# Early gathers and finer last pieces in the expert stage of an attention and mixture-of-experts kernel

## The chip, the cores and the metric

The kernel runs on one core of a Trainium2 chip. The metric is the device time of one execution in microseconds (us). The kernel before took 372.62 us (median of three runs, 371.12 to 372.86).

## The reference, cut to what matters

A post-norm transformer layer on x of shape (2, 1024, 128), all float32: 16-head attention with a relative bias added behind the softmax and a layer norm of its own, a residual and a layer norm, then a feed-forward part of eight experts, a residual and a last layer norm.

```python
logits = xf @ Wr.T                                  # xf: 2048 x 128
topk_vals, topk_idx = jax.lax.top_k(logits, 2)
w = softmax(topk_vals)
sort_idx = argsort(topk_idx.reshape(-1))            # 4096 rows, sorted by expert
rev = sort_idx // 2
perm = xf[rev]
chunks = perm.reshape(8, 512, 128)                  # equal chunks, not by expert
h = gelu(einsum('ecd,edf->ecf', chunks, W1), approximate=False)
eo = einsum('ecf,efd->ecd', h, W2).reshape(4096, 128)
out = zeros.at[rev].add(eo * sw[:, None])
x = _layernorm(x + out)
```

## The kernel before, in words

**Up to the routing.** Attention runs in five iterations of 4, 4, 4, 2 and 2 tiles of 128 tokens for each group of heads. ScalarE takes the exponentials (L656), TensorE makes scores and value products (L736, L747), VectorE norms. The router's logits, top 2 and ranks follow each iteration. GpSimd (POOL in the profile) scatters each token's row with its destination and weight (130 floats, `ROWF`) into `by_rank` in HBM (L549). Some rows at the borders of experts are mended by a last small scatter (L557), which must have landed before anything is gathered.

**The eight chunks.** Chunk c is 512 rows, as 128 partitions by four tiles t of 128 (`BLOCK` is 4). For each chunk:

- GpSimd gathers the rows from `by_rank` into one of three buffers `xg` (L565, `AHEAD` is 3).
- TensorE turns them in four transposes into a bank of PSUM (`turn_rows`, L944), and VectorE copies them to `xg_t` (`copy_rows`, L1393).
- GpSimd takes the destinations and the weights out of the gathered rows into two small tiles (`take_meta`, L572 and L573), says so with `meta_taken`, and gathers chunk c + 3 into the buffer that is now free.
- TensorE makes the first product in four matmuls of 512 columns, one for each quarter f of the 512 hidden units (`first_product`, L953). ScalarE applies GELU to each (L679).
- TensorE makes the second product, four matmuls of 128 columns for each tile t (`second_product`, L958), and raises `chunk_done` once for the chunk.
- VectorE multiplies each tile by its weights (`weigh_y`, L1396), and raises `y_ready` once for the chunk.
- GpSimd scatters the four tiles into `by_slot` in HBM (L580), one indirect DMA each.

The last chunk differs: its four tiles have a count of `chunk_done` and of `y_ready` each.

Nothing schedules this: the order on each engine is as written. TensorE is a chunk ahead with the first product, and turns the rows of chunk c + 2 between the first product of c + 1 and the second product of c. GpSimd does `take_meta(c + 1)` and its gather ahead of the four scatters of chunk c. The sync engine (SP) loads W1 and W2 for each chunk (L431, L434).

**The end.** TensorE copies the residual rows through matmuls with the identity into PSUM (L1016). When all 32 scatters have landed, SP loads `by_slot` back in four DMAs (L440), and TensorE, which has waited for the same, first runs 12 matmuls of 512 columns whose result is not used (`keep_clock_up`, L695), and then adds the loaded rows to the residual in PSUM (L1028), for each quarter of the tokens. VectorE takes the statistics of each quarter (L1189 to L1195), GpSimd the inverse root (L601), ScalarE norms (L684), SP stores (L447). `keep_clock_up` is also called ahead of the ranks of the last iteration (L934) and ahead of the first chunk.

Of the kernel before, what the change touches and what calls it, by code (L numbers as in the profile page):

```python
# [16 lines left out]
P = 128  # L17
# [10 lines left out]
FC = FF // P  # L28

# [33 lines left out]
AHEAD = 3  # L63
# [35 lines left out]
def build(nc, x_rows, x_t, w_qkv_t, bias_toeplitz, bias_last, gamma, beta, wr_t, w1, w2, out):  # L99
    ctx = ExitStack()  # L100
    with ctx:
# [104 lines left out]
        meta_w = sb("meta_w", [P, NE, BLOCK])  # L206
        xg = [sb(f"xg{i}", [P, 4, ROWF]) for i in range(AHEAD)]
# [10 lines left out]
        y_g = [xt_sb[:, (2 + i) * CHUNK:(3 + i) * CHUNK].rearrange("p (t d) -> p t d", d=E) for i in range(2)]  # L218
        h_t = [probs[:, FC * i:FC * i + FC, :] for i in range(2)]
# [79 lines left out]
        gathered = [sem(f"gathered{i}") for i in range(AHEAD)]  # L299
# [19 lines left out]
        meta_taken = sem("meta_taken")  # L319
# [10 lines left out]
        LAST_SLOTS = [SLOTS[0], SLOTS[1], SLOTS[4], SLOTS[5]]  # L330
# [43 lines left out]
        def _(sp):  # L374
# [48 lines left out]
            for c in range(NE):  # L423
                if c == 2:

                    sp.wait_ge(rows_sent, 2 * LAST_TOKENS * 16)
                    sp.dma_start(heads_old[:], by_rank.rearrange("(e r) d -> e r d", e=NE)[:, 0:TAIL, :]
                                 ).then_inc(heads_loaded, 16)
                if c >= 2:
                    sp.wait_ge(hidden_ready, (c - 1) * FC)  # L430
                sp.dma_start(w1_g[c % 2], w1[c]).then_inc(w1_loaded[c % 2], 16)  # L431
                if c >= 2:
                    sp.wait_ge(chunk_done, c - 1)
                sp.dma_start(w2_g[c % 2], w2[c].rearrange("(c f) d -> f c d", f=P)).then_inc(w2_loaded[c % 2], 16)  # L434
# [18 lines left out]
        def _(pool):  # L453
# [47 lines left out]
            step(nc.gpsimd.memset(xg[0][:], 0.0))  # L501
# [13 lines left out]
            pool.dma_start(fill, xg[0][:].rearrange("p t n -> p (t n)").unsqueeze(1).broadcast_to([P, NE * NR // (4 * P), 4 * ROWF])  # L515
# [48 lines left out]
            def gather(c):  # L564
                pool.indirect_dma_start(out=xg[c % AHEAD][:].rearrange("p t n -> p (t n)"), out_offset=None, in_=by_rank,  # L565
                                        in_offset=bass.IndirectOffsetOnAxis(ap=slot_row[:, c:c + 1], axis=0)
                                        ).then_inc(gathered[c % AHEAD], 16)

            def take_meta(c):
                pool.wait_ge(xg_turned, c + 1)  # L570
                settle(pool)
                nc.gpsimd.tensor_copy(meta_to[:, c].unsqueeze(2), xg[c % AHEAD][:, :, TO:TO + 1])  # L572
                own(nc.gpsimd.tensor_copy(meta_w[:, c].unsqueeze(2), xg[c % AHEAD][:, :, WEIGHT:WEIGHT + 1]))  # L573
                pool.sem_inc(meta_taken, 1)
                if c + AHEAD < NE:
                    gather(c + AHEAD)
# [16 lines left out]
            for t in range(BLOCK):  # L593
                pool.wait_ge(y_ready, NE + t)
                settle(pool)
                scatter(NE - 1, [t])
# [8 lines left out]
        def _(act):  # L605
# [70 lines left out]
            for c in range(NE):  # L676
                for f in range(FC):
                    act.wait_ge(hidden_ready, c * FC + f + 1)
                    nc.scalar.activation(h_t[c % 2][:, f, :], SLOTS[f], ACT.Gelu).then_inc(gelu_done, 1)  # L679

# [9 lines left out]
        def _(pe):  # L690
# [243 lines left out]
            keep_clock_up(5)  # L934
# [6 lines left out]
            def turn_rows(c):  # L941
                pe.wait_ge(gathered[c % AHEAD], 16 * (c // AHEAD + 1))
                for t in range(BLOCK):
                    last = nc.tensor.transpose(bank[:, c % 2, t * P:(t + 1) * P], xg[c % AHEAD][:, t, 0:E], ident[:])  # L944
# [44 lines left out]
            def second_products(c):  # L989
                pe.wait_ge(w2_loaded[c % 2], 16 * (c // 2 + 1))  # L990
                pe.wait_ge(gelu_done, (c + 1) * FC)
                if c >= 2:
                    pe.wait_ge(y_ready, c - 1)
                for t in range(BLOCK):
                    last = second_product(c, SLOTS[4 + c % 2], t)
                last.then_inc(chunk_done, 1)
# [17 lines left out]
            pe.wait_ge(y_ready, NE - 1 + BLOCK)  # L1014
# [4 lines left out]
            keep_clock_up(12, SLOTS[7])  # L1019
# [14 lines left out]
        def _(dve):  # L1034
# [360 lines left out]
            def weigh_y(c, slot, t):  # L1395
                return nc.vector.tensor_scalar(y_g[c % 2][:, t, :], slot[:, t * P:(t + 1) * P], meta_w[:, c, t:t + 1],  # L1396
                                               None, ALU.mult)
# [3 lines left out]
            for c in range(NE):  # L1401
                if c + 2 < NE:
                    copy_rows(c + 2)
                dve.wait_ge(meta_taken, c + 1)
                dve.wait_ge(chunk_done, c + 1)
                if c >= 2:
                    dve.wait_ge(slots_sent[c % 2], c // 2 * BLOCK * 16)
                if c + 1 < NE:
                    for t in range(BLOCK):
                        ins = weigh_y(c, SLOTS[4 + c % 2], t)  # L1410
                    ins.then_inc(y_ready, 1)
            for t in range(BLOCK):
                dve.wait_ge(chunk_done, NE + t)
                weigh_y(NE - 1, LAST_SLOTS[t], t).then_inc(y_ready, 1)

# [53 lines left out]
```

## Time and profile before

| | |
|---|---|
| median of three runs | 372.62 us |
| the profiled execution, its own time | 374.44 us |
| its span in the profile | 372.7 us |
| mean granted TensorE clock, share of full | 0.96 |
| TensorE busy | 339.5 us (91%) |
| ScalarE busy | 271.5 us (73%) |
| VectorE busy | 133.4 us (36%) |
| GpSimd busy | 111.6 us (30%) |
| `keep_clock_up` ahead of the combining, L695 | 351.38 to 356.28 us |

The profile shows one execution. The span is the time between its first and last instruction, and some 1.7 us lie around it. Starts are counted from the span's start. A DMA issued by GpSimd appears as a GpSimd instruction of about 1 us in which GpSimd writes the descriptors, and the transfer goes on after it.

### The profile page before, as it was taken

What the parts mean: (1) busy time and instruction counts of PE and PEld (TensorE: products, weight loads), DVE (VectorE), ACT (ScalarE), POOL (GpSimd) and SP (SyncE); (2) the same over time, 40 slices, a digit from 0 to 9 for tenths busy, and PEclk for the clock granted to TensorE, in tenths of its full rate; (3) what the DMA queues carried; (4) which work ended last, traced back from release to release, by engine and by line L of the source; (5) the groups of instructions that cost most, each with busy time, mean ns of one, the idle gap of its engine ahead of it and who ended that gap; (6) DMA issues with size and microseconds to landing.
All of it is one profiled execution on the core that took longest, in us unless ns stands there. A gap on an engine that the chain in (4) does not pass through costs nothing.

```text
span 372.7 us, 6792 instructions
## 1 busy us (share of the span) xinstructions
PE 339.5 (91%) x2746; PEld 133.6 (36%) x2749; DVE 133.4 (36%) x495; ACT 271.5 (73%) x327; POOL 111.6 (30%) x146
## 2 busy tenths in 40 slices
PE   7779999999999999999999999997599999998590
PEld 4322222222232222122223343342234677685240
DVE  4850215447734224413201751543621121322042
ACT  2579999999999999999999999996123422312014
POOL 9100260001500440200260207204264176557422
PEclk9989999999999999999999999999659999999786
DMA  4768529920270014200010001000004233331243
GB/s 138 202 187 204 128 103 378 387 79 2 62 194 6 21 38 130 75 0 3 7 52 2 2 2 45 16 3 30 1 30 146 88 123 127 132 106 43 91 169 113
DMA packets 21629, 34.15 MB, mean 92 GB/s; under 512 B 2685, under 2 KB 15484, under 8 KB 21468
## 3 DMA queue, kind: packets, MB, share of 16 engines
q1 hardware_dynamic: 15980, 16.64, 15.4%
q0 software_dynamic: 5184, 16.34, 12.8%
q10 hardware_dynamic: 432, 0.72, 0.6%
q8 instruction: 22, 0.36, 0.4%
q14 instruction: 11, 0.09, 0.1%
HBM read 13.12 MB, written 14.27 MB: 73 GB/s over the span
## 4 chain that ended last, share of the span: by engine, by line
ACT 48%; PE 36%; DVE 6%; DMA 3%; issue 3%; POOL 2%; DVEq 0%; ACTq 0%; POOLq 0%
ACT probs L656 46%; PE bank L747 9%; PE s L953 7%; PE s L958 7%; PE s L736 5%; PE bank L695 1%; DVE qk_max L1053 1%; DMA xt_sb<-in_x_t 1%; PE bank L778 1%; POOL by_rank L549 1%; DVE stats L1189 1%; PE s L703 1%; PE bank L944 1%; POOL by_slot L580 1%; DMA xg<-by_rank,slot_row 1%
## 5 line engine op out<-in xcount | busy, mean ns | idle before, releaser
L656 ACT ACTIVATE probs<-s 128x1024 f32<-128x1024 f32 x256 | 236.1, 1172 | 3.9 <-PE s L736 2.2
L747 PE MATMUL bank<-probs,v_aug 128*16 128x512 f32 (+1 forms) x1280 | 135.8, 514 | 1.3 <-DVE v_aug L1077 0.8
L549 POOL DMA_INDIRECT by_rank<-pay,row_idx x32 | 31.2, 976 | 82.2 <-DVE pay L1281 73.9
L679 ACT ACTIVATE probs<-s 128x512 f32<-128x512 f32 x32 | 19.1, 597 | 45.3 <-PE s L953 45.3
L736 PE MATMUL s<-q_all,toep 64*128 64x256 bf16 (+1 forms) x384 | 45.9, 311 | 2.7 <-ACT probs L656 0.2
L736 PE MATMUL s<-q_all,k_all 64*128 64x512 bf16 x256 | 41.1, 386 | 1.9 <-ACT probs L656 1.3
L747 PEld LDWEIGHTS bank<-probs,v_aug 128*16 128x16 f32 x1280 | 24.5, 95 | 48.7 <-issue 40.7
L580 POOL DMA_INDIRECT by_slot<-xt_sb,meta_to x32 | 30.8, 963 | 23.5 <-DVE xt_sb L1396 13.6
L527 POOL TENSOR_TENSOR rstd<-var_eps,expo 128x4 f32<-128x4 f32 (+1 forms) x10 | 9.0, 899 | 82.9 <-DVE var_eps L1195 82.9
L958 PE MATMUL s<-w_g,probs 128*128 128x128 f32 x256 | 29.8, 275 | 0.8 <-ACT probs L679 0.8
L736 PEld LDWEIGHTS s<-q_all,toep 64*128 64x128 bf16 x384 | 13.2, 94 | 47.6 <-ACT probs L656 37.8
L958 PEld LDWEIGHTS s<-w_g,probs 128*128 128x128 f32 x256 | 29.1, 192 | 1.6 <-issue 1.6
L953 PE MATMUL s<-xt_sb,w_g 128*128 128x512 f32 x64 | 28.9, 594 | 0.4 <-DVE xt_sb L1393 0.4
L736 PEld LDWEIGHTS s<-q_all,k_all 64*128 64x128 bf16 x256 | 8.7, 94 | 40.2 <-ACT probs L656 35.6
L1174 DVE RECIPROCAL rden<-bank 128x16 f32<-128x16 f32 (+1 forms) x20 | 4.7, 237 | 48.3 <-PE bank L765 48.3
L684 ACT ACTIVATE pay<-s,shift,rstd 128x128 f32<-128x128 f32 x14 | 5.2, 458 | 23.0 <-DVE shift L1428 22.8
L1396 DVE TENSOR_SCALAR xt_sb<-s,meta_w 128x128 f32<-128x128 f32 x32 | 9.3, 345 | 26.3 <-PE s L958 26.3
L1168 DVE COPY out_t<-bank 128x512 f32<-128x512 f32 (+1 forms) x20 | 11.6, 580 | 18.7 <-PE bank L747 18.3
L1393 DVE COPY xt_sb<-bank 128x512 f32<-128x512 f32 x8 | 5.5, 692 | 29.4 <-PE bank L944 29.4
L953 PEld LDWEIGHTS s<-xt_sb,w_g 128*128 128x128 f32 x64 | 11.6, 190 | 12.4 <-issue 12.4
L695 PE MATMUL s<-q_all,ones_bf 128*128 128x512 bf16 x34 | 11.5, 489 | 3.1 <-DVE var_eps L1195 2.4
L765 PE MATMUL bank<-ident,out_t 128*128 128x128 f32 x64 | 11.4, 290 | 0.6 <-DVE out_t L1168 0.6
(194 smaller groups left out, 280.3 us busy)
## 6 DMA issues: line engine op xcount, KB each, us to landing
by_rank<-xg POOLq DMA_DIRECT2D x1, 8580.0 KB, 27.5
w_g<-in_w SPq DMA_DIRECT2D x16, 256.0 KB, 2.9
q_all<-part SPq DMA_DIRECT2D x24, 128.0 KB, 5.4
toep<-in_bias_toeplitz SPq DMA_DIRECT2D x1, 2048.0 KB, 11.6
v_aug<-by_slot SPq DMA_DIRECT2D x4, 512.0 KB, 5.4
k_all<-part SPq DMA_DIRECT2D x12, 128.0 KB, 2.4
toep<-part SPq DMA_DIRECT2D x12, 128.0 KB, 2.5
xb<-in_x_rows POOLq DMA_DIRECT2D x1, 1024.0 KB, 7.4
```

What stands on the lines that cost most here:

```text
L549: pool.indirect_dma_start(out=by_rank, in_=pay[k][:, t, :], in_offset=None, out_offset=bass.IndirectOffsetOnAxis(ap=row_idx[:, k, t:t + 1] ...
L580: pool.indirect_dma_start(out=by_slot, in_=y_g[c % 2][:, t, :], in_offset=None, out_offset=bass.IndirectOffsetOnAxis(ap=meta_to[:, c, t:t ...
L656: nc.scalar.activation(probs[:, at:at + GROUP, :], GROUPS[g % BUFS], ACT.Exp, scale=SCALE).then_inc(probs_ready, 1)
L679: nc.scalar.activation(h_t[c % 2][:, f, :], SLOTS[f], ACT.Gelu).then_inc(gelu_done, 1)
L695: nc.tensor.matmul(slot, ones_bf[:], q_all[:, 0, LOW], start=True, stop=True)
L736: last = nc.tensor.matmul(GROUPS[g % BUFS][:, j, i * nt * P:(i + 1) * nt * P], k_set[b][rows, pair, c * P:(c + 1) * P], q_all[rows, pair, ...
L747: last = nc.tensor.matmul(bank[OW * hh:OW * hh + VW, u % 2, 0:nt * P], v_aug[:, b * KC + c, h * VW:(h + 1) * VW], probs[:, at, i * nt * P: ...
L765: last = nc.tensor.transpose(bank[:, i, st * P:(st + 1) * P], out_t[i][:, st * P:(st + 1) * P], ident[:])
L953: nc.tensor.matmul(SLOTS[f], w1_g[c % 2][:, f * P:(f + 1) * P], xg_t[c % 2], start=True, stop=True).then_inc(hidden_ready, 1)
L958: last = nc.tensor.matmul(slot[:, t * P:(t + 1) * P], h_t[c % 2][:, f, t * P:(t + 1) * P], w2_g[c % 2][:, f, :], start=(f == 0), stop=(f = ...
L1168: nc.vector.tensor_copy(out_t[i][:, 0:nt * P], bank[:, i, 0:nt * P]).then_inc(out_copied, 1)
L1396: return nc.vector.tensor_scalar(y_g[c % 2][:, t, :], slot[:, t * P:(t + 1) * P], meta_w[:, c, t:t + 1], None, ALU.mult)
```

## The change

1. Each chunk has a buffer of its own for the gathered rows: three as before, and five in a part of `probs` that the chunks don't use. GpSimd issues all eight gathers one behind the other, ahead of everything else of the stage.
2. `take_meta` is gone. VectorE converts the destinations (a cast of 128x4) between `copy_rows` and `weigh_y`, and `weigh_y` reads the weight in the gathered row itself. `meta_taken` and `meta_w` are gone.
3. The second products, weighings and scatters of chunks 5 and 6 go by halves of the chunk: two tiles, a count, two tiles, a count. The second half goes to a bank of PSUM that `turn_rows` no longer needs. Chunks 0 to 4 stay whole, chunk 7 stays by tiles. `piece(c, t)` is the count up to tile t of chunk c.
4. The first product of chunk 7 goes by halves of the rows: eight matmuls of 256 columns in place of four of 512, in four groups, each with one GELU of 128x2x256. The first two groups hold all hidden units of tiles 0 and 1. The second product of tiles 0 and 1 waits for two GELUs, that of tiles 2 and 3 for all four.
5. `keep_clock_up` ahead of the last ranks goes from 5 to 3 matmuls, and ahead of the combining from 12 to 10.

```diff
+HALF_CHUNK = CHUNK // 2
-AHEAD = 3
+OWN_ROWS = 3
-        meta_w = sb("meta_w", [P, NE, BLOCK])
-        xg = [sb(f"xg{i}", [P, 4, ROWF]) for i in range(AHEAD)]
+        xg_first = [sb(f"xg{i}", [P, BLOCK, ROWF]) for i in range(OWN_ROWS)]
...
+        spare = probs[:, 2 * FC:, :].rearrange("p r n -> p (r n)")
+        xg = [xg_first[c][:] if c < OWN_ROWS else
+              spare[:, (c - OWN_ROWS) * BLOCK * ROWF:(c - OWN_ROWS + 1) * BLOCK * ROWF].rearrange("p (t n) -> p t n", n=ROWF)
+              for c in range(NE)]
...
-        LAST_SLOTS = [SLOTS[0], SLOTS[1], SLOTS[4], SLOTS[5]]
+        LAST_SLOTS = [SLOTS[4], SLOTS[5], SLOTS[0], SLOTS[1]]
+        HALVED = NE - 3
+        def piece(c, t):
+            if c < HALVED:
+                return c + 1
+            if c < NE - 1:
+                return HALVED + 2 * (c - HALVED) + t // 2 + 1
+            return HALVED + 2 * (NE - 1 - HALVED) + t + 1
+        def result_slot(c, t):
+            if c == NE - 1:
+                return LAST_SLOTS[t]
+            return bank[:, (c + 1) % 2, :] if c >= HALVED and t >= 2 else SLOTS[4 + c % 2]
...
-            def gather(c):
-                pool.indirect_dma_start(out=xg[c % AHEAD][:].rearrange("p t n -> p (t n)"), out_offset=None, in_=by_rank,
+            for c in range(NE):
+                pool.indirect_dma_start(out=xg[c].rearrange("p t n -> p (t n)"), out_offset=None, in_=by_rank,
                                         in_offset=bass.IndirectOffsetOnAxis(ap=slot_row[:, c:c + 1], axis=0)
-                                        ).then_inc(gathered[c % AHEAD], 16)
-
-            def take_meta(c):
-                pool.wait_ge(xg_turned, c + 1)
-                settle(pool)
-                nc.gpsimd.tensor_copy(meta_to[:, c].unsqueeze(2), xg[c % AHEAD][:, :, TO:TO + 1])
-                own(nc.gpsimd.tensor_copy(meta_w[:, c].unsqueeze(2), xg[c % AHEAD][:, :, WEIGHT:WEIGHT + 1]))
-                pool.sem_inc(meta_taken, 1)
-                if c + AHEAD < NE:
-                    gather(c + AHEAD)
+                                        ).then_inc(gathered[c], 16)
...
-            for c in range(AHEAD):
-                gather(c)
-            take_meta(0)
             for c in range(NE):
-                if c + 1 < NE:
-                    take_meta(c + 1)
-                    pool.wait_ge(y_ready, c + 1)
-                    settle(pool)
-                    scatter(c, range(BLOCK))
...
+                for t in range(BLOCK):
+                    if t == 0 or piece(c, t) > piece(c, t - 1):
+                        pool.wait_ge(y_ready, piece(c, t))
+                        settle(pool)
+                    scatter(c, [t])
...
-            keep_clock_up(5)
+            keep_clock_up(3)
             route_ranks(LAST)
...
+                if c >= HALVED:
+                    pe.wait_ge(xg_copied, c + 2)
...
-            first_product(NE - 1, range(FC))
+            pe.wait_ge(w1_loaded[1], NE // 2 * 16)
+            pe.wait_ge(xg_copied, NE)
+            for i in range(FC):
+                for f in range(i % 2 * 2, i % 2 * 2 + 2):
+                    last = nc.tensor.matmul(SLOTS[i][:, f % 2 * HALF_CHUNK:(f % 2 + 1) * HALF_CHUNK],
+                                            w1_g[1][:, f * P:(f + 1) * P],
+                                            xg_t[1][:, i // 2 * HALF_CHUNK:(i // 2 + 1) * HALF_CHUNK], start=True, stop=True)
+                last.then_inc(hidden_ready, 1)
...
-            pe.wait_ge(gelu_done, NE * FC)
+            pe.wait_ge(y_ready, piece(NE - 2, 0))
             for t in range(BLOCK):
-                if t == 2:
-                    pe.wait_ge(y_ready, NE - 1)
+                if t % 2 == 0:
+                    pe.wait_ge(gelu_done, (NE - 1) * FC + t + 2)
...
-            keep_clock_up(12, SLOTS[7])
+            keep_clock_up(10, SLOTS[7])
...
-                dve.wait_ge(meta_taken, c + 1)
-                dve.wait_ge(chunk_done, c + 1)
+                nc.vector.tensor_copy(meta_to[:, c].unsqueeze(2), xg[c][:, :, TO:TO + 1])
                 if c >= 2:
                     dve.wait_ge(slots_sent[c % 2], c // 2 * BLOCK * 16)
```

On GpSimd, from the first gather to the scatters of chunk 0, before (`xt_sb` is where the weighed tiles lie):

```order
L565 DMA xg<-by_rank,slot_row 128x520 [waits tails_sent,rows_sent,slots_known]
L565 DMA xg<-by_rank,slot_row 128x520 x2
L572 CAST meta_to<-xg 128x4 [waits xg_turned]
L573 COPY meta_w<-xg 128x4
L565 DMA xg<-by_rank,slot_row 128x520 [waits g_step]
L572 CAST meta_to<-xg 128x4 [waits xg_turned]
L573 COPY meta_w<-xg 128x4
L565 DMA xg<-by_rank,slot_row 128x520 [waits g_step]
L580 DMA by_slot<-xt_sb,meta_to 4096x128 [waits y_ready]
L580 DMA by_slot<-xt_sb,meta_to 4096x128 x3
```

and in the change (the five gathers into `probs` are those of chunks 3 to 7):

```order
L576 DMA by_rank<-tail_rows,tail_to 16896x130 [waits tails_copied,tails_known]
L584 DMA xg<-by_rank,slot_row 128x520 [waits tails_sent,rows_sent,slots_known]
L584 DMA xg<-by_rank,slot_row 128x520 x2
L584 DMA probs<-by_rank,slot_row 128x520 x5
L590 DMA by_slot<-xt_sb,meta_to 4096x128 [waits y_ready]
L590 DMA by_slot<-xt_sb,meta_to 4096x128 x3
```

The casts and copies have left GpSimd, here and between all chunks behind, and all gathers stand ahead of the first scatter. From there GpSimd has scatters alone, with a wait for `y_ready` ahead of each piece.

On TensorE, from the second product of chunk 6 to that of chunk 7, before (`s` and `bank` are PSUM):

```order
L958 MATMUL s<-w_g,probs 128x128 [waits y_ready,gelu_done,w2_loaded0]
L958 MATMUL s<-w_g,probs 128x128 x15
L953 MATMUL s<-xt_sb,w_g 128x512 [waits gelu_done,xg_copied,w1_loaded1]
L953 MATMUL s<-xt_sb,w_g 128x512 [waits gelu_done] x3
L958 MATMUL s<-w_g,probs 128x128 [waits gelu_done,w2_loaded1]
L958 MATMUL s<-w_g,probs 128x128 x7
L958 MATMUL s<-w_g,probs 128x128 [waits y_ready]
L958 MATMUL s<-w_g,probs 128x128 x7
```

and in the change:

```order
L965 MATMUL s<-w_g,probs 128x128 [waits y_ready,xg_copied,gelu_done,w2_loaded0]
L965 MATMUL s<-w_g,probs 128x128 x7
L965 MATMUL bank<-w_g,probs 128x128 x8
L1021 MATMUL s<-xt_sb,w_g 128x256 [waits xg_copied,w1_loaded1]
L1021 MATMUL s<-xt_sb,w_g 128x256 x7
L965 MATMUL s<-w_g,probs 128x128 [waits gelu_done,y_ready,w2_loaded1]
L965 MATMUL s<-w_g,probs 128x128 x7
L965 MATMUL s<-w_g,probs 128x128 [waits gelu_done]
L965 MATMUL s<-w_g,probs 128x128 x7
```

The order of the products is the same. The wait for GELU ahead of the second product of chunk 7 now stands twice, for half of the GELUs and for all.

## Rows read from the trace of the kernel before

**Rows 1.** Windows: PE, PEld, DVE, ACT, POOL busy us (instructions), PEclk, DMA share, GB/s.
```profile
284.80:338.70 53.90, 53.90 (x313) 38.92 (x311) 12.72 (x35) 17.91 (x30) 29.24 (x42) 1.00 0.35 113
```

**Rows 2.** Timeline of TensorE: start, length, line, [idle before <-releaser].
```profile
284.70 0.60 PE L944 MATMUL bank<-ident,xg 128*128 128x128 f32 x4
...
327.95 7.31 PE L958 MATMUL s<-w_g,probs 128*128 128x128 f32 x64
335.10 3.60 PE L953 MATMUL s<-xt_sb,w_g 128*128 128x512 f32 x8
339.48 3.81 PE L958 MATMUL s<-w_g,probs 128*128 128x128 f32 x32 [0.78 <-ACT probs L679]
343.73 3.27 PE L1016 MATMUL s<-pay,ident 128*128 128x512 f32 x8 [0.44 <-DVE xt_sb L1396]
346.84 0.59 PE L1016 MATMUL bank<-pay,ident 128*128 128x256 f32 x2
351.38 4.90 PE L695 MATMUL bank<-q_all,ones_bf 128*128 128x512 bf16 x11 [3.94 <-DMA by_slot<-xt_sb,meta_to]
```

**Rows 3.** Timeline of GpSimd, from the first scatter of chunk 4 to the last.
```profile
326.63 0.98 POOL L580 DMA_INDIRECT by_slot<-xt_sb,meta_to  x1 [2.73 <-DVE xt_sb L1396]
...
330.44 0.96 POOL L580 DMA_INDIRECT by_slot<-xt_sb,meta_to  x1 [0.30 <-issue]
331.40 0.19 POOL L572 CAST meta_to<-xg 128x4 int32<-128x4 f32 x1
...
333.71 0.97 POOL L580 DMA_INDIRECT by_slot<-xt_sb,meta_to  x1 [1.99 <-DVE xt_sb L1396]
...
339.76 0.98 POOL L580 DMA_INDIRECT by_slot<-xt_sb,meta_to  x1 [0.97 <-POOL meta_w L573]
...
348.63 0.96 POOL L580 DMA_INDIRECT by_slot<-xt_sb,meta_to  x1 [0.30 <-issue]
```

**Rows 4.** Timeline of VectorE: weighings of chunks 4 and 5, first tile of 7.
```profile
324.71 1.13 DVE L1396 TENSOR_SCALAR xt_sb<-s,meta_w 128x128 f32<-128x128 f32 x4 [3.31 <-PE s L958]
...
331.79 1.13 DVE L1396 TENSOR_SCALAR xt_sb<-s,meta_w 128x128 f32<-128x128 f32 x4 [2.94 <-PE s L958]
...
340.75 0.35 DVE L1396 TENSOR_SCALAR xt_sb<-s,meta_w 128x128 f32<-128x128 f32 x1 [4.26 <-PE s L958]
```

**Rows 5.** The chain that ended last: start, us, what.
```profile
348.63 2.23 DMA by_slot<-xt_sb,meta_to
...
351.38 4.90 PE bank L695 x11
356.27 2.02 PE s L1028 x4
```

**Rows 6.** DMA view of 350.8 to 351.2, then 279.0 to 279.5: last number us to landing.
```profile
v_aug<-by_slot SPq DMA_DIRECT2D x1, 512.0 KB, 4.0
...
xg<-by_rank,slot_row POOLq DMA_INDIRECT x1, 3.6
```

**Rows 7.** Windows around changes of the granted clock, columns as in rows 1.
```profile
261.00:261.50 0.50, 0.00 (x0) 0.07 (x2) 0.47 (x5) 0.00 (x0) 0.00 (x0) 0.66 0.00 0
...
349.50:350.00 0.50, 0.00 (x0) 0.00 (x0) 0.00 (x0) 0.00 (x0) 0.09 (x1) 0.91 0.00 0
...
356.50:357.00 0.50, 0.50 (x2) 0.17 (x1) 0.00 (x0) 0.00 (x0) 0.00 (x0) 0.77 1.07 434
```

**Rows 8.** Timeline around the last ranks: TensorE's three rows, then VectorE and GpSimd.
```profile
261.84 1.91 PE L695 MATMUL s<-q_all,ones_bf 128*128 128x512 bf16 x4 [2.41 <-DVE var_eps L1195]
...
265.52 1.25 PE L695 MATMUL s<-q_all,ones_bf 128*128 128x512 bf16 x5 [0.27 <-DVE logits L1240]
267.32 0.18 PE L816 MATMUL bank<-carry_bf,ones_bf 128*128 128x8 bf16 x1 [0.55 <-DVE mask L1262]
...
271.71 0.15 DVE L1380 CAST tail_to<-tail_sum 128x1 int32<-128x1 f32 x1
...
271.29 0.96 POOL L549 DMA_INDIRECT by_rank<-pay,row_idx  x1 [0.30 <-issue]
```

More of the change, by code:

```diff
@@ L298, in build @@
         chunk_done = sem("chunk_done")
-        gathered = [sem(f"gathered{i}") for i in range(AHEAD)]
+        gathered = [sem(f"gathered{c}") for c in range(NE)]
         xg_turned = sem("xg_turned")
@@ L432, in _ @@
                 if c >= 2:
-                    sp.wait_ge(chunk_done, c - 1)
+                    sp.wait_ge(chunk_done, piece(c - 2, BLOCK - 1))
                 sp.dma_start(w2_g[c % 2], w2[c].rearrange("(c f) d -> f c d", f=P)).then_inc(w2_loaded[c % 2], 16)
@@ L674, in _ @@
             nc.scalar.activation(act_spare[:], ones[:, 0:1], ACT.Gelu)
-            for c in range(NE):
+            for c in range(NE - 1):
                 for f in range(FC):
@@ L941, in turn_rows @@
             def turn_rows(c):
[L942 removed]
+                pe.wait_ge(gathered[c], 16)
                 for t in range(BLOCK):
[L944 removed]
+                    last = nc.tensor.transpose(bank[:, c % 2, t * P:(t + 1) * P], xg[c][:, t, 0:E], ident[:])
                 last.then_inc(xg_turned, 1)
@@ L992, in second_products @@
                 if c >= 2:
-                    pe.wait_ge(y_ready, c - 1)
+                    pe.wait_ge(y_ready, piece(c - 2, BLOCK - 1))
+                if c >= HALVED:
+                    pe.wait_ge(xg_copied, c + 2)
                 for t in range(BLOCK):
-                    last = second_product(c, SLOTS[4 + c % 2], t)
-                last.then_inc(chunk_done, 1)
+                    last = second_product(c, result_slot(c, t), t)
+                    if t == BLOCK - 1 or piece(c, t + 1) > piece(c, t):
+                        last.then_inc(chunk_done, 1)
             for c in range(NE - 2):
@@ L1004, in _ @@
             second_products(NE - 2)
-            first_product(NE - 1, range(FC))
+            pe.wait_ge(w1_loaded[1], NE // 2 * 16)
+            pe.wait_ge(xg_copied, NE)
+            for i in range(FC):
+                for f in range(i % 2 * 2, i % 2 * 2 + 2):
[3 more added lines that the diff above has]
+                last.then_inc(hidden_ready, 1)
             pe.wait_ge(w2_loaded[1], NE // 2 * 16)
-            pe.wait_ge(gelu_done, NE * FC)
+            pe.wait_ge(y_ready, piece(NE - 2, 0))
             for t in range(BLOCK):
-                if t == 2:
-                    pe.wait_ge(y_ready, NE - 1)
+                if t % 2 == 0:
+                    pe.wait_ge(gelu_done, (NE - 1) * FC + t + 2)
                 second_product(NE - 1, LAST_SLOTS[t], t).then_inc(chunk_done, 1)
-            pe.wait_ge(y_ready, NE - 1 + BLOCK)
+            pe.wait_ge(y_ready, piece(NE - 1, BLOCK - 1))
             for at, n, _ in SUMS:
@@ L1403, in _ @@
                     copy_rows(c + 2)
-                dve.wait_ge(meta_taken, c + 1)
-                dve.wait_ge(chunk_done, c + 1)
+                nc.vector.tensor_copy(meta_to[:, c].unsqueeze(2), xg[c][:, :, TO:TO + 1])
                 if c >= 2:
                     dve.wait_ge(slots_sent[c % 2], c // 2 * BLOCK * 16)
[L1408 to L1414, printed above, removed]
+                for t in range(BLOCK):
+                    if t == 0 or piece(c, t) > piece(c, t - 1):
+                        dve.wait_ge(chunk_done, piece(c, t))
+                    ins = weigh_y(c, t)
+                    if t == BLOCK - 1 or piece(c, t + 1) > piece(c, t):
+                        ins.then_inc(y_ready, 1)
             for q in range(5):
```

18 lines of the change are left out of this document (8 added, 10 removed).

## The prediction
> **What bounds the kernel now.** The page says 91% TensorE, but the change lies in the expert stage, so I read that stretch alone. A window over it shows TensorE busy for all of its 53.90 us, at a granted clock of 1.00 [rows 1]: nothing that GpSimd, VectorE or ScalarE does is late there until the last chunk. The stage's start, a gather that has to land, is at 284.70 already past [rows 2].
>
> At the end this turns. TensorE's timeline has one gap, 0.78 us at 339.48, where the second product of chunk 7 waits for the last GELU, and after the residual matmuls (last end 346.84 + 0.59 = 347.43) it stands still for 3.94 us [rows 2]. The chain of waits says for what: the last scatter, issued at 348.63, which landed 2.23 us later, at 350.86 [rows 5]. VectorE had weighed the first tile of chunk 7 at 341.10 [rows 4], so the data was long there. GpSimd was the late one: it starts chunk 4 at 326.63, chunk 5 at 333.71, chunk 6 at 339.76 and goes on without a pause to 348.63 [rows 3]. **GpSimd's queue from chunk 4 on bounds the end of the stage**, and the last eight scatters stand directly behind one another.
>
> After the landing comes a second, smaller bound. SP loads `by_slot` back; the first of four loads lands 4.0 us after its issue at 350.94 (350.86 and 0.08 for SP; estimated from [rows 5, 6]), so at 354.94. But TensorE is in 12 matmuls of `keep_clock_up` until 356.27 [rows 5], at the low level of its clock, 1.2 GHz: they take 4.90 us [rows 2]. So the combining starts 1.33 us later than its data allows.
>
> **The change, part by part.**
>
> *GpSimd's queue.* Two scatters in a row start (330.44 - 326.63) / 3 = 1.27 us apart [rows 3]. The cast and copy between chunks cost more than their 0.19 us each: from the end of the last scatter of chunk 5 to 339.76 there is 339.76 - 333.71 - 3 x 1.27 - 0.96 = 1.28 us, where a scatter waits only 0.30. And chunk 5 started at 333.71 because its `y_ready` came when all four tiles were weighed, 331.79 + 1.13 = 332.92 [rows 4]; the scatter follows 0.79 us behind.
>
> With the change the queue holds nothing but scatters. Chunk 4 stays whole and starts at 326.63 as before. Then 15 more steps of 1.267 us bring the last one to 326.63 + 19.0 = 345.63, if every piece is ready in time:
> - Chunk 5, first half, is due at 331.70. The row at 327.95 holds the second products of chunks 5 and 6, 7.15 us up to 335.10, so half a chunk is 1.79 us [rows 2]. The weighing of chunk 5 began 0.26 us behind 327.95 + 3.58; so the half ends at 329.9 and is weighed (two tiles, half of 1.13) at 330.5, and 0.79 for the wake-up gives 331.3. In time by 0.4 us.
> - Chunk 6, first half, is due at 336.8, and is ready at 331.7 + 1.8 + 0.6 + 0.8 = 334.9.
> - Chunk 7, first tile, is due at 341.8. See below: it is ready at 341.1. Its other tiles come 0.9 us apart and are due 1.27 us apart.
>
> The last scatter moves from 348.63 to 345.63: **minus 3.0 us**. Bounds: 3.4 if the weighing of chunk 4 (324.71, some 0.4 us behind the product's end, unlike that of chunk 5) was held back by something that goes; 2.6 if each piece slips by what chunk 5 has to spare.
>
> *Chunk 7 by halves.* The first product has the same columns: 3.60 us for four matmuls of 512 [rows 2]. I take eight of 256 at the same, since the residual's matmuls, three of 512 and one of 256, take 3.11 us up to the last of 256, which takes 0.59 with the pipeline's end [rows 2]; the most it could cost is one record's length more, 0.4 us. The GELU of the second group is done when the first product ends, so the gap of 0.78 us goes: TensorE starts the second product at 338.7 and the residual ends at 347.43 - 0.8 = 346.6. The first tile is weighed at 340.3 instead of 341.1, and a scatter can follow at 341.1. These 0.8 us **are not added**: landing is now at 345.63 + 2.23 = 347.86, and TensorE, next in line, is done 1.2 us ahead of it.
>
> *The matmuls ahead of the combining.* TensorE starts them 0.52 us behind the landing (351.38 - 350.86), now at 348.38. Ten at the low level take 10/12 of 4.90, 4.08 us, to 352.46; at 2.4 GHz half, to 350.4. The first load lands at 347.86 + 4.08 = 351.94. So the combining starts at 352.46 or at 351.94, 3.81 or 4.33 us earlier: beyond the 3.0 it gains **0.81 (low) or 1.33 (high)**. Its first quarter took 2.02 us, of which the first 0.5 us at the low level, which rose at about 356.77 [rows 5, 7]. All at the high level saves up to 0.1; all at the low level would cost some 1.5 more. I take 0.8: clock low in these matmuls and up soon behind them, as before.
>
> *The last statistics, roots and stores* follow the combining by the same steps as before and shift with it.
>
> *Gathers.* They are issued in a row from 277.9. The first is issued as before, and the second too: it lands 3.6 us behind 279.20, at 282.8 [rows 6], and is needed at 284.70. All others are needed 5 us or more later. Cost **0**, cover 1.9 us for chunk 1. GpSimd has no other work until the first scatter; SP's weight loads, on the same DMA engines (0.35 busy in the stage [rows 1]), have a chunk of time to spare.
>
> *VectorE's cast.* About 0.15 us as the one at 271.71 [rows 8], eight times, in waits of 2.9 us or more ahead of a weighing [rows 4]: **0**. A cast at 271.71 lies within a scatter that took 0.96 us like all others [rows 8], so GpSimd isn't held up by it.
> The Trainium skill has a rule against this part ("SBUF — State Buffer", section "Who interferes with whom"): copies and casts of VectorE can take the port pair that it shares with GpSimd, and GpSimd, which writes the descriptors of its DMAs through it, stands still for that long. The trace doesn't show it at 271.71.
>
> *New waits of TensorE* (for `xg_copied` and halves of `y_ready`): rows copied a whole chunk earlier. **0**.
>
> *`keep_clock_up(3)`.* The five matmuls end 0.55 us before the mask for which TensorE waits, at 267.32 [rows 8]; two fewer only widen the gap. **0**, with 0.3 us either way if the clock changes at another point and the dummies ahead of chunk 0 end later than its gather.
>
> **Sum:** 3.0 + 0.8 = 3.8 us. The profiled execution has a span of 372.7 and a time of 374.44, so it would have 368.9 and 370.6. It was 1.8 us above the median; against the median of 372.62 the forecast is **368.8 us**.
>
> **The rivals.**
> - *The clock stays high to the end.* TensorE is now idle for 348.38 - 346.6 = 1.8 us, not 3.94. Before, the level fell at about 349.95, 2.5 us after its last matmul [rows 7]. Against: it once fell at about 261.2, and TensorE had stopped at 261.84 - 2.41 = 259.43, 1.7 us before [rows 7, 8]. Then the gain is 3.0 + 1.33 + 0.1 = 4.4: 368.2.
> - *The clock is low through the first quarter of the combining*, because it falls in the short idle time between the fewer dummies and the first load. Gain 3.0 + 0.8 - 1.5 = 2.3: 370.3.
> - *The cast blocks GpSimd.* For chunks 5, 6 and 7 it falls into a busy queue: 3 x 0.17 = 0.5 us. Gain 3.3: 369.3. This is the mechanism of the page named above.
> - *The queue doesn't close up*: every piece pays the wake-up of 0.79 us in place of 0.30, at 8 waits from chunk 5 on 3.9 us, which eats the 3.0. Then only the dummies' 0.8 is left, less the 0.9: 372.7. Against: chunk 7 had a wait for each tile already, and went at 1.27 us [rows 3].
> - *Slower: the eight gathers share the DMA engines* instead of following each other, so chunk 1's rows land with the last gather: issued some 7 x 1.27 = 8.9 us behind 277.9 and landing 3.6 us later, 290.4. TensorE would stand still for 5.7 us at 284.70; from 288.5 on it decides. Less the 3.8, 374.5. Against: the second gather landed in 3.6 us with a third behind it.
>
> **How the numbers follow.** Forecast 0.60, clock high 0.15, clock low in the combining 0.08, cast 0.05, queue doesn't close up 0.07, gathers share 0.03, others 0.02 split. 0.5% is 1.9 us, about what a measurement can tell from no change here (the three runs lie 1.7 us apart). The first four cases gain more than that: faster 0.89; the fifth is the same, 0.08 with small mishaps; slower 0.03. The range takes in the high clock with 3.4 for the queue (367.4) and the low clock in the combining with half a microsecond of slippage (370.7).
>
> **What would show it.** Right: scatters from the first of chunk 4 to the last 1.27 us apart, the last 19.0 us after that first; TensorE's last residual matmul before the last landing by about 1.2 us; no gap ahead of chunk 7's second product; combining 4.6 us behind the landing where it was 5.4. Wrong: a pause in GpSimd's timeline ahead of chunk 5 or 6; a gap of TensorE at the turning of chunk 1's rows; a first product of chunk 7 longer than 4 us; the residual ending behind the last landing; the combining at the low level.

## The result, and the profile after

In the measurement that belongs to the change the kernel took 366.98 us (median of six runs, 366.63 to 368.50) where the kernel before took 372.74 (six runs, 371.12 to 374.50). The ratio is 0.9852, its 95% interval 0.9823 to 0.9881. The forecast was 368.8 with a range from 367.4 to 370.7: the direction was right, the gain was under-stated, and the median lies 0.4 us outside the range.

The profiled execution took 368.50 us, with a span of 366.7 against 372.7. The first turning of rows is the point at which the expert stage starts on TensorE. It lies at 281.38 us before and at 280.04 after. So the 6.0 us of the two spans are 1.34 us ahead of that point and 4.66 us behind it (91.32 and 86.66 us from there to the end). In the following, "from the first turning" means this count.

The timeline of GpSimd after, from the first scatter of chunk 4, answers to [rows 3]:

```profile
324.94 0.96 POOL L590 DMA_INDIRECT by_slot<-xt_sb,meta_to  x1 [2.70 <-DVE xt_sb L1415]
...
328.72 0.96 POOL L590 DMA_INDIRECT by_slot<-xt_sb,meta_to  x1 [0.30 <-issue]
330.08 0.96 POOL L590 DMA_INDIRECT by_slot<-xt_sb,meta_to  x1 [0.40 <-issue]
...
333.87 0.95 POOL L590 DMA_INDIRECT by_slot<-xt_sb,meta_to  x1 [0.30 <-issue]
335.13 0.96 POOL L590 DMA_INDIRECT by_slot<-xt_sb,meta_to  x1 [0.30 <-issue]
...
343.98 0.96 POOL L590 DMA_INDIRECT by_slot<-xt_sb,meta_to  x1 [0.30 <-issue]
```

Chunk 5 starts at 330.08 and chunk 6 at 335.13, both directly behind the chunk ahead: the stretches of 2.31 us (331.40 to 333.71) and 1.28 us between the scatters of two chunks are now 0.40 and 0.30. From the first scatter of chunk 4 to the last it takes 19.04 us, where it took 22.00.

TensorE's timeline, answering to [rows 2]:

```profile
333.77 3.62 PE L1021 MATMUL s<-xt_sb,w_g 128*128 128x256 f32 x16
337.22 3.73 PE L965 MATMUL s<-w_g,probs 128*128 128x128 f32 x32
341.40 3.27 PE L1035 MATMUL s<-pay,ident 128*128 128x512 f32 x8 [0.44 <-DVE xt_sb L1415]
344.51 0.59 PE L1035 MATMUL bank<-pay,ident 128*128 128x256 f32 x2
346.56 2.10 PE L702 MATMUL bank<-q_all,ones_bf 128*128 128x512 bf16 x9 [1.45 <-DMA by_slot<-xt_sb,meta_to]
350.33 3.70 PE L1047 MATMUL s<-v_aug,ident 128*128 128x512 f32 x8 [1.67 <-DMA v_aug<-by_slot]
```

The first product of chunk 7 takes 3.62 us in halves (3.60 before), and the second product follows it without a gap. `keep_clock_up` now takes 2.10 us (9 of its 10 records), not 4.90, and behind it TensorE waits 1.67 us for the load. So its number is no longer what sets the start of the combining.

The chain of waits, answering to [rows 5]:

```profile
341.45 0.96 POOL by_slot L590
...
343.98 2.23 DMA by_slot<-xt_sb,meta_to
...
346.28 4.00 DMA v_aug<-by_slot
350.29 0.04 issue
350.33 2.00 PE s L1047 x4
```

From GpSimd it goes straight to the load by SP and from there to the combining; before, the matmuls of `keep_clock_up` stood in that place. The windows say why they are short (columns as in rows 1):

```profile
345.20:346.50 1.30, 0.00 (x0) 0.13 (x2) 0.00 (x0) 0.00 (x0) 0.00 (x0) 1.00 0.15 50
348.70:350.30 1.60, 0.00 (x0) 0.00 (x0) 0.00 (x0) 0.00 (x0) 0.00 (x0) 1.00 1.00 392
350.30:352.30 2.00, 1.97 (x5) 1.01 (x6) 0.00 (x0) 0.00 (x0) 0.00 (x0) 1.00 1.00 399
```

The granted clock stays at 1.00, 2.4 GHz, through both idle times and the first quarter of the combining. Before it stood at 0.50, 1.2 GHz, from about 349.9 to about 356.7 [rows 7].

### The profile page after: what moved, and what is told of

Read it like the earlier page. It is cut to its first block, busy times and chain, and to the rows that moved or that the text cites. A ratio compares the mean times of both kernels' runs of the same rounds, so it can differ in the third digit from the quotient of the medians.

```text
span 366.7 us, 6769 instructions
## 1 busy us (share of the span) xinstructions
PE 335.2 (91%) x2750; PEld 134.1 (37%) x2753; DVE 134.5 (37%) x503; ACT 271.7 (74%) x327; POOL 108.7 (30%) x130
## 4 chain that ended last, share of the span: by engine, by line
ACT 48%; PE 36%; DVE 6%; DMA 4%; issue 2%; POOL 2%; DVEq 0%; ACTq 0%; POOLq 0%; SPq 0%
ACT probs L659 47%; PE bank L754 9%; PE s L965 7%; PE s L960 7%; PE s L743 5%; DVE qk_max L1072 1%; DMA xt_sb<-in_x_t 1%; DMA v_aug<-by_slot 1%; PE bank L785 1%; POOL by_rank L568 1%; DVE stats L1208 1%; PE s L710 1%; PE bank L951 1%; PE bank L965 1%; DMA xg<-by_rank,slot_row 1%
## 5 line engine op out<-in xcount | busy, mean ns | idle before, releaser
L682 ACT ACTIVATE probs<-s 128x512 f32<-128x512 f32 x28 | 16.7, 597 | 36.8 <-PE s L960 36.8
L965 PE MATMUL s<-w_g,probs 128*128 128x128 f32 x224 | 26.3, 275 | 0.0
L965 PEld LDWEIGHTS s<-w_g,probs 128*128 128x128 f32 x224 | 25.7, 192 | 0.1
L960 PE MATMUL s<-xt_sb,w_g 128*128 128x512 f32 x56 | 25.3, 594 | 0.4 <-DVE xt_sb L1412 0.4
L960 PEld LDWEIGHTS s<-xt_sb,w_g 128*128 128x128 f32 x56 | 10.1, 191 | 10.9 <-issue 10.9
L772 PEld LDWEIGHTS bank<-ident,out_t 128*128 128x128 f32 x64 | 6.6, 140 | 12.2 <-issue 10.2
```

What stands on the lines that cost most here:

```text
L772: last = nc.tensor.transpose(bank[:, i, st * P:(st + 1) * P], out_t[i][:, st * P:(st + 1) * P], ident[:])
L960: nc.tensor.matmul(SLOTS[f], w1_g[c % 2][:, f * P:(f + 1) * P], xg_t[c % 2], start=True, stop=True).then_inc(hidden_ready, 1)
L965: last = nc.tensor.matmul(slot[:, t * P:(t + 1) * P], h_t[c % 2][:, f, t * P:(t + 1) * P], w2_g[c % 2][:, f, :], start=(f == 0), stop=(f = ...
```

## The experiments

Times of single executions of this kernel lie up to 5 us apart (the kernel before: 370.37 to 375.27 in 40 runs), so the theories are told apart by distances within a trace. All of the following come from the timelines, in us: the first turning from the span's start; from the first turning to the last scatter's issue; from the issue of the first load by SP to the first statistics of VectorE; from the first turning to the end.

| kernel | first turning | to last scatter | load to statistics | to the end |
|---|---|---|---|---|
| before | 281.38 | 67.25 | 7.38 | 91.32 |
| changed | 280.04 | 63.94 | 6.07 | 86.66 |
| x1, changed again | 281.41 | 63.92 | 6.29 | 86.89 |
| x11, changed again | 281.31 | 63.94 | 5.97 | 86.59 |
| x2, 12 and 5 in keep_clock_up | 282.04 | 63.95 | 6.32 | 86.96 |
| x3, parts 1 and 2 alone | 281.56 | 66.24 | 6.25 | 89.24 |
| x4, before with 10 and 3 | 278.44 | 67.25 | 7.97 | 91.96 |
| x5, chunk 7's product whole | 278.61 | 64.39 | 5.93 | 86.99 |
| x6, chunks 5 and 6 whole | 281.74 | 66.24 | 6.14 | 89.06 |
| x7, no keep_clock_up at the end | 281.48 | 63.96 | 8.04 | 88.92 |
| x8, before, VectorE padded | 281.95 | 67.26 | 7.44 | 91.35 |
| x9, finer pieces | 278.59 | 63.39 | 5.97 | 86.01 |

Each row is one trace. The three of the changed kernel agree within 0.02 us up to the last scatter, and within about 0.3 us in the last two columns, so smaller differences there are not read as effects.

**x1, the changed kernel again.** No edit.

> The changed kernel again, unchanged. It tells how much of the 6.0 us between the two profiled spans is the kernel and how much is the execution. From the start of the turning of chunk 0's rows to the end of the span it took 91.3 us before (372.7 - 281.38) and 86.7 after (366.7 - 280.04), 4.7 less; the other 1.3 us lie ahead of that, where TensorE ran one group of value products at 22.5 us at the low level before and at the high level after. Theory A: this early part is chance of the execution: here the first turning may start anywhere from 279 to 282 us, and the rest is again 86.7 us within 0.3. Rival B: it comes with the change (another place of the code or of the buffers), and is again at 280.0 within 0.2. Time against before: 0.984 to 0.988 in either case.

Measured: ratio 0.9867 (0.9782 to 0.9952); the first turning at 281.41, the rest 86.89. Theory A holds. The early difference is told by two windows, of the kernel before and of x1, columns as in rows 1:

```profile
22.00:23.00 1.00, 0.53 (x4) 0.15 (x8) 0.97 (x3) 1.00 (x3) 0.00 (x0) 0.61 0.42 111
```

```profile
22.00:23.00 1.00, 0.68 (x7) 0.13 (x8) 0.97 (x3) 1.00 (x3) 0.00 (x0) 0.77 0.72 187
```

In both the clock falls at about 22.3 to 22.6 us, within the first value products, which ScalarE then waits for; in the profile of the changed kernel it didn't fall there (granted 1.00). From the same score matmuls behind these products on (27.05 us before, 25.58 after) the changed kernel is 1.47 us ahead. The first turning came at 280.0 without the fall and at 281.3 to 282.0 with it, in both kernels and their relatives.

A third form of the start, in x4, x5 and x9, turns first at 278.4 to 278.6. There the clock fell as well, at 14.2 to 14.7 us, but that is not what makes it short: the first matmuls of the program, the projections, are quicker. This is their row after, and then in x5:

```profile
4.95 6.25 PE L710 MATMUL s<-xt_sb,wqkv_sb 128*128 128x512 f32 x8 [1.16 <-DMA xt_sb<-in_x_t]
```

```profile
4.85 3.67 PE L706 MATMUL s<-xt_sb,wqkv_sb 128*128 128x512 f32 x8 [1.06 <-DMA xt_sb<-in_x_t]
```

They took 3.67 us in x4, x5 and x9 and 5.37 to 6.25 us in the nine other traces. The granted clock reads 1.00 in all of them there, so the traces don't say why.

**x2, 12 and 5 matmuls again in the changed kernel.**

```diff
-            keep_clock_up(3)
+            keep_clock_up(5)
-            keep_clock_up(10, SLOTS[7])
+            keep_clock_up(12, SLOTS[7])
```

> The changed kernel with 12 and 5 matmuls of keep_clock_up as before, in place of 10 and 3. Theory A: the idle time of TensorE ahead of them, 1.5 us where it was 3.9, is what keeps the clock high; 12 then take 2.5 us, end at about 3.1 us behind the last landing, and the first load lands at 4.1, so the combining starts 4.1 us behind the last landing as in the changed kernel and the time is the same within 0.2 us. Rival B: the number is what matters, the combining starts 0.8 us later and the time is 0.8 us up.

Measured: ratio to before 0.9851 (0.9769 to 0.9933), load to statistics 6.32 and 86.96 to the end, as x1 (6.29, 86.89). Twelve took 2.53 us at the high level. Theory A: with the short idle time ahead, ten or twelve makes no difference.

**x3, parts 1 and 2 alone.** The changed kernel with the numbers of x2 and

```diff
-        HALVED = NE - 3
+        HALVED = NE - 1
-            for i in range(FC):
-                for f in range(i % 2 * 2, i % 2 * 2 + 2):
...
+            first_product(NE - 1, range(FC))
```

(and ScalarE's four last GELUs, the slots and the waits as before).

> Parts 1 and 2 alone: a buffer for each chunk, all gathers first, cast on VectorE; chunks 5 and 6 whole, chunk 7's first product in four matmuls of 512 columns, 12 and 5 matmuls of keep_clock_up. Theory A: GpSimd starts chunk 5 as late as before, since y_ready of the whole chunk sets it, and only chunk 6 closes up: from the first scatter of chunk 4 to the last 21.0 us (before 22.0, changed 19.0); TensorE's gap of 0.78 us stays; its idle time ahead of keep_clock_up is 2.9 us, the clock falls in it, and the combining starts 5.4 us behind the landing. Together 1.0 to 1.4 us faster than before, 0.996 to 0.9975. Rival B: the cast and copy on GpSimd were all that held the queue: 19.0 us and 3.3 us or more faster.

Measured: ratio 0.9960 (0.9918 to 1.0001). The last scatter is 1.01 us earlier than before, counted from the first turning; the queue's timeline shows where:

```profile
326.46 0.95 POOL L590 DMA_INDIRECT by_slot<-xt_sb,meta_to  x1 [2.70 <-DVE xt_sb L1403]
...
333.91 0.96 POOL L590 DMA_INDIRECT by_slot<-xt_sb,meta_to  x1 [2.70 <-DVE xt_sb L1403]
...
338.96 0.96 POOL L590 DMA_INDIRECT by_slot<-xt_sb,meta_to  x1 [0.30 <-issue]
```

Chunk 5 still waits 2.70 us for VectorE, and chunk 6 follows with the 0.30 us of any scatter. So the cast and copy cost 1.0 us once, at chunk 6. From the first scatter of chunk 4 to the last it took 21.34 us, not the 21.0 expected, since chunk 4 started 0.35 us earlier than before and chunk 5 did not. The 1.0 to 1.4 us in all that theory A named were too few, 2.1 by the trace: the combining gained 1.1 us as well (6.25 for 7.38), since the clock, low from about 350.3 in x3, was high again by 354, ahead of the combining, and not within it as before. That part of the expectation was wrong.

**x4, the numbers alone in the kernel before.**

```diff
-            keep_clock_up(5)
+            keep_clock_up(3)
-            keep_clock_up(12, SLOTS[7])
+            keep_clock_up(10, SLOTS[7])
```

> The kernel before with only the numbers of keep_clock_up of the change, 10 and 3. Theory A: TensorE stands still for 3.9 us ahead of them as before, so the clock is low, ten take 4.1 us, and the combining starts 4.6 us behind the last landing instead of 5.4: 0.8 us faster if the clock rises soon behind them, nothing if the first quarter of the combining is then at the low level. 0.998 to 1.000. Rival B: this part brings the 1.3 us of the changed kernel by itself.

Measured: ratio 0.9999 (0.9951 to 1.0047), nothing gained. Load to statistics took 7.97 us, 0.6 more than before: after a fall at 349 the clock was still low through the first quarter of the combining, as these windows of x4 show:

```profile
349.00:350.00 1.00, 1.00 (x4) 0.30 (x3) 0.00 (x0) 0.00 (x0) 0.00 (x0) 0.50 0.95 156
...
352.00:353.00 1.00, 0.86 (x1) 0.50 (x2) 0.00 (x0) 0.00 (x0) 0.00 (x0) 0.50 1.01 385
...
355.00:356.00 1.00, 1.00 (x3) 0.44 (x2) 0.04 (x1) 0.00 (x0) 0.00 (x0) 0.60 0.17 70
```

The combining started earlier, 4.15 us behind the issue of the load for 5.13 before, but at the low level, which took back what that brought. The fall itself lay elsewhere: 0.7 us after `keep_clock_up` had begun and 1.0 us behind the issue of the load, where before it came 1.0 us ahead of the load. So this one trace doesn't separate the number of matmuls from the place of the fall; that nothing is gained rests on the ten runs.

**x5, the first product of chunk 7 whole.** The changed kernel without part 4.

```diff
-            for i in range(FC):
-                for f in range(i % 2 * 2, i % 2 * 2 + 2):
...
+            first_product(NE - 1, range(FC))
+            pe.wait_ge(gelu_done, NE * FC)
```

(and ScalarE's last GELUs, the slots and the other waits as before).

> The changed kernel with the first product of chunk 7 in four matmuls of 512 columns again, and the wait for all four GELUs. Theory A: TensorE's gap of 0.78 us ahead of the second product is back and the residual ends 0.8 us later, but GpSimd's queue of scatters doesn't feel it: the first tile of chunk 7 is weighed some 1.1 us later than in the changed kernel (338.7), a scatter can follow at 340.6, and it is due at 340.2, so the last scatter slips by 0.4 us at most: 19.0 to 19.5 us from the first scatter of chunk 4 to the last. From first turning to the end 86.7 to 87.2. Rival B: part 4 carried the gain, and 1 us or more is lost.

Measured (one run, 367.35 us): the last scatter 0.45 us later than in the changed kernel, 19.50 us behind the first of chunk 4; 86.99 to the end. The timeline of GpSimd in x5 shows the one pause that part 4 removes:

```profile
337.51 0.97 POOL L590 DMA_INDIRECT by_slot<-xt_sb,meta_to  x1 [0.30 <-issue]
339.20 0.96 POOL L590 DMA_INDIRECT by_slot<-xt_sb,meta_to  x1 [0.72 <-DVE xt_sb L1403]
```

**x6, chunks 5 and 6 whole.** The changed kernel with `HALVED = NE - 1`.

> The changed kernel with chunks 5 and 6 whole, so without part 3. Theory A: chunk 5's scatters start 7.45 us behind chunk 4's as in the kernel with parts 1 and 2 alone, and the last one 21.3 us behind the first of chunk 4; the halves are worth 2.3 us of the 2.96. TensorE stands still for 3.7 us ahead of keep_clock_up, the clock falls somewhere in it, and from the issue of the first load to the first statistics it takes 6.5 to 8 us instead of 6.1. From first turning to the end 89.2 to 90.8. Rival B: part 4 alone closes the queue.

Measured (one run, 372.57 us, with the late fall at the start): last scatter at 66.24, 2.30 us later than in the changed kernel and the same as in x3. So part 4 is worth nothing while the queue is held by chunk 5, and 0.45 us once it isn't. From the issue of the load to the statistics it took 6.14 us and not the 6.5 or more expected, though TensorE had stood still for 3.81 us: the clock fell only at about 350.5 and was high again from about 353.9.

**x7, no keep_clock_up ahead of the combining.**

```diff
-            keep_clock_up(10, SLOTS[7])
```

> The changed kernel without any keep_clock_up ahead of the combining. Theory A: TensorE then stands still for 1.1 + 4.1 = 5.6 us, the clock is low when the first load lands, and the first quarter takes 3.5 us instead of 2.0: from the issue of the first load to the first statistics 7.6 us instead of 6.1, and 88.2 from first turning to the end. Rival B: the matmuls are of no use by now, since they end 1.7 us ahead of the load: 86.7.

Measured (one run, 372.10 us, late fall at the start): 8.04 us from load to statistics (7.6 expected), 2.0 more than with the ten, and 2.3 more to the end. Windows of x7:

```profile
349.00:350.00 1.00, 0.00 (x0) 0.00 (x0) 0.00 (x0) 0.00 (x0) 0.00 (x0) 1.00 0.77 168
350.00:351.00 1.00, 0.00 (x0) 0.00 (x0) 0.00 (x0) 0.00 (x0) 0.00 (x0) 0.50 0.86 332
...
355.00:356.00 1.00, 1.00 (x2) 0.36 (x2) 0.21 (x1) 0.00 (x0) 0.00 (x0) 0.50 0.01 4
```

The clock fell at 350.0, 3.5 us behind the last residual matmul, and was low for the whole first quarter. The ten matmuls are useful, even though they end 1.7 us ahead of the load.

**x8, the kernel before with VectorE's program shifted.** Eight memsets of one column at its start.

```diff
+            for pad in (w_sum, gap):
+                for i in range(ST):
+                    nc.vector.memset(pad[:, i:i + 1], 0.0)
```

> The kernel before with eight small memsets more on VectorE at its very start (their tiles are written again before they are read). The weighing of chunk 4 began 0.46 us behind the end of its second product, at the same place in both runs with the old VectorE program, where the others began 0.10 to 0.26 us behind. Theory A: this delay belongs to a place in VectorE's program (the loading of its instructions), not to the take_meta of GpSimd: with eight instructions ahead it is gone at chunk 4 (first scatter of chunk 4 at 44.9 us behind the first turning instead of 45.25) and may turn up elsewhere. Rival B: it comes with the old order of waits, and stays: 45.25.

Measured (one run, 375.10 us): the first scatter of chunk 4 at 44.89 from the first turning, for 45.25 before, and the last one at 67.26 for 67.25. So, going by this one run and the two traces with the old program (45.25 in both), the 0.36 us hang on the place in VectorE's program, and they cost nothing in the kernel before, since chunk 5 waits for its own results there. That it is the loading of instructions is likely but not shown.

**x9, finer pieces.** The changed kernel with chunk 4 by halves and chunk 5 as one, one and two tiles.

```diff
-        HALVED = NE - 3
+        HALVED = NE - 4
+        PIECES = {4: [1, 1, 2, 2], 5: [1, 2, 3, 3], 6: [1, 1, 2, 2], 7: [1, 2, 3, 4]}
...
+            return sum(PIECES.get(k, [1])[-1] for k in range(c)) + PIECES.get(c, [1] * BLOCK)[t]
...
+            if c == 5:
+                return [SLOTS[5], bank[:, 0, :], SLOTS[4], SLOTS[4]][t]
+            if c == 6:
+                return [SLOTS[5], bank[:, 1, :]][t // 2]
```

> The changed kernel with finer pieces: chunk 4 by halves, chunk 5 as tile 0, tile 1 and tiles 2 and 3, chunk 6 by halves, in other slots of PSUM, with the waits for them; the rest as changed. Theory A: in the changed kernel chunk 5's first scatter follows chunk 4's last at 5.14 us behind the first instead of 5.06, so both limits (the queue and the readiness of the first half) lie together, and only both moved help: chunk 4 starts 1.3 us earlier, chunk 5's first tile is ready 1.1 us earlier, then chunk 7's first tile binds (ready at 59.5 us behind the first turning), and the last scatter is issued 63.3 us behind the first turning instead of 63.94. The last landing, and with it the end, is 0.5 to 0.7 us earlier: 86.1 from first turning to the end, ratio to the changed kernel 0.998. Rival B: chunk 7 by tiles was already bound by TensorE, and nothing is gained: 86.7 to 86.9.

Measured: last scatter at 63.39 and 86.01 to the end, 0.6 us less than the changed kernel, as theory A had it. Chunk 4 started 2.3 us earlier, not 1.3, but the queue then paused for chunk 5's first tile (1.54 us), its later tiles (0.65) and chunk 7's first tile (0.56), so TensorE's pace sets the last scatter here. Its ratio to before is 0.9876 (0.9825 to 0.9927), and its median 367.75 us where the changed kernel beside it had 368.92; their intervals overlap, so the times alone don't tell them apart.

**x11, the changed kernel a third time.** No edit.

> The changed kernel once more, unchanged, for the size of the difference and its spread. Theory A: the kernel's own part of the difference is 4.4 to 4.7 us (from first turning to the end, 91.3 against 86.7 and 86.9), and the start, up to the first turning, comes from the same spread for both (278.4 to 282.0 in ten profiles): over many executions the medians differ by 4 to 5 us, ratio 0.987 to 0.989, less than the 5.8 first measured. Rival B: the start is also faster in the changed kernel, and the ratio stays at 0.985 or below.

Measured: 368.92 us (nine runs), ratio 0.9895 (0.9854 to 0.9936). All 19 runs of the changed kernel have a median of 368.50, all 40 of the kernel before 372.79: 4.3 us apart (a ratio of 0.9885), near the 4.4 to 4.7 of the traces. Theory A: some 1.1 to 1.5 us of the first 5.8 were chance. An estimate fits this: an execution of the changed kernel with the short start would take about 278.5 + 86.7 + 1.7 = 366.9 us, and five of the six runs behind the first result took 366.63 to 367.33. The one that was profiled is the sixth, at 368.50.

## Why the prediction was off, point by point

- *What bounds the end.* Held: GpSimd's queue of scatters bounds the end. But TensorE's pace sets where the queue starts: while chunk 5 was whole (before, x3, x6) its first scatter waited for its own results, so the queue ran unbroken from chunk 5 or 6 on, and only the halves let it run from chunk 4 on. TensorE's one gap of 0.78 us is gone.
- *The queue, minus 3.0.* Measured 3.31 (67.25 to 63.94). The span from chunk 4's first scatter to the last is the forecast's 19.0. The 0.3 missing is the late weighing of chunk 4, which the forecast named as a bound (3.4) and took to stay. It is gone wherever VectorE's program is shifted (x3, x8), so it was no gain that the change was made for. By experiment 1.0 us comes from the cast and copy that left GpSimd (x3), 2.3 us from the halves of chunks 5 and 6 with part 4 there (x6), of which 0.45 need part 4 (x5). The 0.35 of chunk 4 lie within these 2.3: alone they bring nothing (x8).
- *The combining, 0.8.* **This step failed**: "clock low in these matmuls and up soon behind them, as before". Measured 1.31 (7.38 to 6.07): the combining started 4.1 us behind the last landing and not 4.6. The clock stayed high, which the forecast had as a rival with 0.15. It was high in the changed kernel, x1, x2, x5, x9 and x11, where TensorE was idle for 0.7 to 1.5 us ahead of `keep_clock_up`. And even where it fell (x3, x6, idle 2.9 and 3.8 us) the term was 1.1 to 1.2, since the clock was high again ahead of the combining. The forecast had two falls to go by, 2.5 us behind TensorE's stop [rows 7] and 1.7 us behind it [rows 8], and leaned on the second, with an idle time of 1.8 us. The idle time came out at 1.45. At this place no trace has a fall sooner than 2.5 us behind the residual's matmuls. The fall of rows 8 came behind two short pauses, 0.27 and 0.61 us, and in the changed kernel even sooner behind the stop, by about 1.35 us (257.97 to 259.32); why falls come sooner there isn't shown.
- *The part ahead of the stage, put at nothing.* **This failed too, and it alone took the median out of the range.** The queue and the combining together make 4.6 for 3.8, which gives 368.0 and lies inside. The other 1.0 us, or 1.1 against the 372.74 measured beside it, lie ahead of the first turning, where the change only takes two matmuls from `keep_clock_up` (0.13 us by the traces, see below). Between the two profiled executions they are the clock's fall at 22 to 26 us (1.47 us); for the runs without a profile the cause can only be guessed from the forms of the start. The forecast compared with one profiled execution and a median of three, and the range had no term for what executions differ by, though the three runs shown were already 1.7 us apart. So the size of the miss is luck of the six runs: the median of all 19, 368.50, lies inside the range, and their distance from the kernel before, 4.3 us, is 0.5 more than forecast. The lower end was also wider than its own working: the high clock with 3.4 for the queue gives 372.62 - 4.83 = 367.8, not 367.4.
- *Chunk 7 by halves, TensorE not added.* Held: the residual ended 1.1 us ahead of the last landing (1.2 forecast), and the halves cost nothing (3.62 us).
- *Gathers at no cost.* Held: TensorE turned chunk 1's rows without a wait, and the last of the eight landed 4.2 us behind its issue. The slower rival didn't happen.
- *VectorE's cast, 0.* Held: GpSimd's scatters stay 1.26 to 1.27 us apart where casts fall among them. The casts themselves differ. A timeline of VectorE after, three casts among the scatters above, and one of x3, where a scatter runs from 336.43 to 337.39:

```profile
327.43 0.23 DVE L1423 CAST meta_to<-probs 128x4 int32<-128x4 f32 x1
...
330.92 0.16 DVE L1423 CAST meta_to<-probs 128x4 int32<-128x4 f32 x1
...
334.49 0.30 DVE L1423 CAST meta_to<-probs 128x4 int32<-128x4 f32 x1
```

```profile
336.61 0.16 DVE L1411 CAST meta_to<-probs 128x4 int32<-128x4 f32 x1
```

  The cast at 327.43 began just ahead of the scatter at 327.46, the order that the rival assumed, and the scatter kept its time and its 0.96 us. The one at 334.49 lies within GpSimd's scatter of 333.87 to 334.82 and takes 0.30 us; but those at 330.92 and, in x3, at 336.61 also began within a scatter and took 0.16. The Trainium skill ("SBUF — State Buffer", "Who interferes with whom") has whichever starts first keep the shared pair for its whole instruction. The row at 334.49 alone would agree with that. The three others show nothing of it, so the runs don't bear the rule out here, and what makes some of them longer stays open.
- *keep_clock_up(3).* Held: from the start of `keep_clock_up` ahead of the last y (261.84 before, 260.37 after) to the first turning it took 19.54 and 19.67 us, 0.13 more and within the 0.3 given. By itself part 5 brings nothing (x2, x4).

## What to carry to other kernels

When an engine's queue of equal steps bounds the end, count the steps from the last point at which it was idle: everything that interrupts it from there on costs its full length, while a delay that a later wait absorbs costs nothing, and a piece handed over finer is worth the wait that it removes and no more. A shorter idle time of TensorE is worth more than its length, since what follows may then run at the high level; but matmuls that only keep the clock up are to be judged by when the data lands: ten or twelve made no difference here, none cost 2 us. And where executions of the same kernel differ by several us for reasons at the other end of the program, measure from a mark inside the trace, and put that spread into the range.

## What the runs showed of the hardware that had not been expected

- The start comes in three forms, and moves the first turning from 278.4 to 282.0 us. The first eight matmuls of the projections took 3.67 us in three traces (first turning 278.4 to 278.6) and 5.37 to 6.25 us in nine, with a granted clock of 1.00 in all. Among the nine, the clock fell at 22.1 to 23.1 us in eight (281.3 to 282.0) and not at all in one (280.0).
- Behind the residual's matmuls the clock fell 2.5 us after the last of them in the kernel before, 2.6 in x3, 3.5 in x7 (346.54 to 350.0), 3.7 in x6 (346.81 to about 350.5, just as `keep_clock_up` was about to start) and 4.5 in x4 (344.49 to 349.0, when `keep_clock_up` was already running).
- Eight memsets of one column at the start of VectorE's program took away a delay of 0.36 us at an instruction some 320 us later, in the one run made of it.
